# Starting a pipelined decoder layer before its weights and tables are prepared

### Which function is being tuned?

```python
x = layernorm(x + rwkv(x))            # token shift mix, k, v, r projections, a recurrence over time, Wo
x = layernorm(x + cross_attn(x, ctx)) # 16 heads of 16, 77 context rows, rms norm and rope on q and k
x = layernorm(x + ffn(x))             # both activations and weights quantised, inner size 1024
def weight_quant(w):
    scale = 1.0 / clip(mean(abs(w)), 1e-5)
    return clip(round(w * scale), -1, 1) / scale
```

### Which lines change?

SP issues `vec`, `x_t` of batch 0 and the three weights WK, WR, WV first, then the rest; the tokens of batch 1 come after all the weights. The three FFN weights have a staging tile each (`hid`, `hid_int`, and four fifths of `p_t`) and a semaphore each, and are loaded without a wait in between. `schedule` gets a function `warm`, which each engine calls ahead of each unrolled step. In it:

- GpSimd, ahead of step 1, fills and makes masks and unit matrices, then the rope tables by six products with broadcast operands. Only constants remain ahead of step 0.
- VectorE, ahead of step 1, sums the three FFN weights; ahead of step 2 it gets the three means and reciprocals at once and rounds `wd`; ahead of step 3 it rounds `wu` and `wg`.
- PE starts once the three weights are in, waits for masks and the other weights ahead of step 1, multiplies the three column sums at once ahead of step 2, and waits for the integers ahead of step 4.
- SP waits for the masks ahead of step 2.

```diff
-        stage = hid[:, :, :].rearrange("p j n -> p (j n)")
-        stage2 = hid_int[:, :, :].rearrange("p j n -> p (j n)")
+        stages = [hid[:, :, :].rearrange("p j n -> p (j n)"), hid_int[:, :, :].rearrange("p j n -> p (j n)"),
+                  p_t[:, 0:4, :, :].rearrange("p q s t -> p (q s t)")]
...
             for i in range(2 * first):
+                warm(i)
                 step(i // 2, i % 2)
...
+            sp.dma_start(vec[:, :, :], vecs).then_inc(vec_loaded, 16)
+            sp.dma_start(x_t[0][:, :, 1:1 + T], xt_v[0]).then_inc(xt_loaded[0], 16)
+            for n in (WK, WR, WV):
+                load_weight(n, rwkv_w_loaded)
+            sp.dma_start(x_tok[0][:, :, :], x_v[0]).then_inc(x_loaded[0], 16)
+            sp.dma_start(ctx_t[0][:, :, :], ctx_v[0]).then_inc(ctx_loaded[0], 16)
+            for n in (WO, XQ, XK, XV, XO):
+                load_weight(n, w_loaded)
+            load_inputs(1)
...
             for n, (w, t) in enumerate(((wg, G), (wu, G), (wd, INNER // P))):
-                if n:
-                    sp.wait_ge(dve_setup, 4 * n)
...
+                sp.dma_start(stages[n].rearrange("p (t n) -> p t n", t=t),
+                             w.rearrange("(t p) n -> p t n", p=P)).then_inc(stage_loaded[n], 16)
...
-            pool.wait_ge(w_loaded, 16 * 16)
-            for j in range(J):
-                for h in range(HEADS):
-                    pool.tensor_tensor(out=qa_t[:, j, h, :], in0=ropeq[:, 0, j, :], in1=nw[:, 0, :], op=ALU.mult)
...
+            def rope_tables():
+                pool.wait_ge(rope_loaded, 16 * 8)
+                for j in range(J):
+                    for n, dst, w in ((0, qa_t, nw), (1, qb_t, nw_sw)):
+                        pool.tensor_tensor(out=dst[:, j, :, :], in0=ropeq[:, n, j, None, :].broadcast_to([P, HEADS, DH]),
+                                           in1=w[:, 0, None, :].broadcast_to([P, HEADS, DH]), op=ALU.mult)
...
+            def warm(i):
+                if i == 1:
+                    matrices()
+                    rope_tables()
...
-            pe.wait_ge(pool_setup, 5)
-            for n in range(3):
-                pe.wait_ge(dve_setup, 1 + 4 * n)
-                mm(pt[:, n:n + 1], ones[:, :], wsum[:, n:n + 1], start=True, stop=True).then_inc(sums_ready, 1)
-            pe.wait_ge(dve_setup, 13)
+            pe.wait_ge(rwkv_w_loaded, 16 * 3)
+
+            def warm(i):
+                if i == 1:
+                    pe.wait_ge(pool_setup, 4)
+                    pe.wait_ge(w_loaded, 16 * 5)
+                if i == 2:
+                    pe.wait_ge(dve_setup, 1)
+                    mm(pt[:, 0:3], ones[:, :], wsum[:, :], start=True, stop=True).then_inc(sums_ready, 1)
+                if i == 4:
+                    pe.wait_ge(dve_setup, 6)
...
+            def weight_sums():
+                for n in range(3):
+                    dve.wait_ge(stage_loaded[n], 16)
+                    last = v.tensor_reduce(out=wsum[:, n:n + 1], in_=stages[n], axis=AX, op=ALU.add,
+                                           apply_absolute_value=True)
+                last.then_inc(dve_setup, 1)
...
+            def warm(i):
+                if i == 1:
+                    weight_sums()
+                if i == 2:
+                    weight_scales()
+                    weight_integers(2, 0)
+                if i == 3:
+                    weight_integers(1, 1)
+                    weight_integers(0, 2)
+                if i == 4:
+                    dve.wait_ge(dve_setup, 6)
...
             def ln_stats(i, b):
+                wait(dve, veps_ready[i], b)
```

More of the change, by code:

```diff
@@ L196, in build @@
         w_loaded = sem("w_loaded")
-        stage_loaded = sem("stage_loaded")
+        rwkv_w_loaded = sem("rwkv_w_loaded")
+        rope_loaded = sem("rope_loaded")
+        stage_loaded = [sem(f"stage_loaded{i}") for i in range(3)]
         pool_setup = sem("pool_setup")
+        consts_ready = sem("consts_ready")
+        tables_ready = sem("tables_ready")
         dve_setup = sem("dve_setup")
@@ L351, in store, with load_weight, load_inputs @@
                 sp.dma_start(out_v[b], outb[p][:, :, :]).then_inc(stored[p], 16)
-            sp.dma_start(vec[:, :, :], vecs).then_inc(vec_loaded, 16)
-            for i in range(2):
+            def load_weight(n, ready):
+                sp.dma_start(w_sb[:, n, :, :], wts[n].rearrange("(g p) o -> p g o", p=P)).then_inc(ready, 16)
+            def load_inputs(i):
                 sp.dma_start(x_t[i][:, :, 1:1 + T], xt_v[i]).then_inc(xt_loaded[i], 16)
@@ L440, in _ @@
-            for j in range(J):
-                for h in range(HEADS):
-                    pool.tensor_tensor(out=qa_t[:, j, h, :], in0=ropeq[:, 0, j, :], in1=nw[:, 0, :], op=ALU.mult)
-                    pool.tensor_tensor(out=qb_t[:, j, h, :], in0=ropeq[:, 1, j, :], in1=nw_sw[:, 0, :], op=ALU.mult)
-            for h in range(HEADS):
-                pool.tensor_tensor(out=ka_t[:, h, :], in0=ropek[:, 0, :], in1=nw[0:S, 1, :], op=ALU.mult)
-                last = pool.tensor_tensor(out=kb_t[:, h, :], in0=ropek[:, 1, :], in1=nw_sw[0:S, 1, :], op=ALU.mult)
@@ new lines, in rope_tables @@
+            def rope_tables():
[4 more added lines that the diff above has]
+                                           in1=w[:, 0, None, :].broadcast_to([P, HEADS, DH]), op=ALU.mult)
+                for n, dst, w in ((0, ka_t, nw), (1, kb_t, nw_sw)):
+                    last = pool.tensor_tensor(out=dst[:, :, :], in0=ropek[:, n, None, :].broadcast_to([S, HEADS, DH]),
+                                              in1=w[0:S, 1, None, :].broadcast_to([S, HEADS, DH]), op=ALU.mult)
+                last.then_inc(tables_ready, 1)
+                pool.wait_ge(tables_ready, 1)
@@ L1004, in ln_aggregate @@
             def ln_aggregate(i, b):
-                dve.wait_ge(dve_setup, 13)
+                dve.wait_ge(consts_ready, 1)
                 dve.wait_ge(stats_ready[i], b + 1)
-                wait(dve, veps_ready[i], b)
                 for j in range(J):
```

141 lines of the change are left out of this document (68 added, 73 removed).

### Where does the old version spend its time?

How to read it: one execution, slowest core, us unless ns; L and a number is a source line. 1 busy time by engine, 2 the same in 40 slices (tenths; PEclk the granted TensorE clock), 3 DMA queues, 4 the chain that set the end, 5 groups by cost and what they waited for, 6 DMA issues and landing times. The chain is left out here.

```text
span 1417.0 us, 22885 instructions
## 1 busy us (share of the span) xinstructions
PE 1198.8 (85%) x6438; PEld 934.8 (66%) x6470; DVE 1081.4 (76%) x2453; ACT 828.8 (58%) x1453; POOL 750.8 (53%) x1294
## 2 busy tenths in 40 slices
PE   0255999999999999989999999999999999998874
PEld 0234677777776777767777777777777777776652
DVE  0667887888887887878978777878878888788533
ACT  0033466666666566656666666657666566666545
POOL 7036555666565565655555455655555555566400
PEclk9987898898898898988989888988989899899985
DMA  4100001001110101001110110001111001100000
GB/s 125 59 16 20 19 20 28 13 20 28 27 28 25 28 27 27 19 19 25 27 28 25 28 27 27 13 21 28 27 26 27 28 27 27 28 13 11 11 8 15
DMA packets 83117, 37.07 MB, mean 26 GB/s; under 512 B 54838, under 2 KB 82486, under 8 KB 82998
## 3 DMA queue, kind: packets, MB, share of 16 engines
q1 hardware_dynamic: 82997, 35.56, 9.4%
HBM read 24.62 MB, written 8.39 MB: 23 GB/s over the span
## 5 line engine op out<-in xcount | busy, mean ns | idle before, releaser
L860 PE MATMUL pb<-q_t,k_blk 128*128 128x256 f32 (+1 forms) x640 | 185.1, 390 | 17.1 <-ACT m_t L666 12.3
L872 PE MATMUL pb<-v_blk,p_t 128*128 128x34 f32 (+2 forms) x1280 | 171.8, 301 | 8.3 <-ACT p_t L674 8.3
L872 PEld LDWEIGHTS pb<-v_blk,p_t 128*128 128x128 f32 (+1 forms) x1280 | 168.5, 216 | 14.8 <-ACT p_t L674 7.4
L524 POOL TENSOR_TENSOR k_blkb<-kt,head_mask 128x1232 bf16<-128x1232 f32 x32 | 84.4, 2639 | 114.9 <-ACT kt L644 114.9
L860 PEld LDWEIGHTS pb<-q_t,k_blk 128*128 128x128 f32 (+1 forms) x640 | 97.5, 186 | 71.3 <-ACT m_t L666 27.3
L648 ACT ACTIVATE gate_silu<-pg,gate_scale 128x512 f32<-128x512 f32 x128 | 88.2, 689 | 91.9 <-PE pu L898 91.9
L1201 DVE TENSOR_REDUCE m_pad<-pb 128x4 bf16<-128x308 f32 x256 | 116.7, 467 | 24.4 <-PE pb L841 24.2
L546 POOL TENSOR_TENSOR dx<-x_t 128x512 f32<-128x512 f32 x32 | 34.8, 1088 | 181.8 <-DMA x_t<-xt 151.2
L679 ACT ACTIVATE hid_int<-hid,magic_p,hid_scale 128x1024 f32<-128x1024 f32 x64 | 75.9, 1234 | 78.3 <-DVE hid_scale L1163 78.2
L1017 DVE SCALAR_TENSOR_TENSOR mix<-dx,vec,x_t 128x256 f32<-128x256 f32 x192 | 114.4, 636 | 0.0
L1139 DVE TENSOR_TENSOR hid<-gate_silu,pu 128x512 f32<-128x512 f32 x128 | 87.3, 682 | 35.1 <-ACT gate_silu L648 34.8
(11 more groups left out here) (169 smaller groups left out, 3271.8 us busy)
## 6 DMA issues: line engine op xcount, KB each, us to landing
x_t<-xt SPq DMA_DIRECT2D x32, 256.0 KB, 2.8
x_tok<-x SPq DMA_DIRECT2D x32, 256.0 KB, 3.0
out<-outb SPq DMA_DIRECT2D x32, 256.0 KB, 2.1
ctx_t<-ctxt SPq DMA_DIRECT2D x32, 77.0 KB, 2.2
w_sb<-wts SPq DMA_DIRECT2D x8, 256.0 KB
v_blk<-v_sb SPq DMA_DIRECT2D x128, 9.6 KB
hid<-wg SPq DMA_DIRECT2D x1, 1024.0 KB, 7.8
hid<-wu SPq DMA_DIRECT2D x1, 1024.0 KB, 4.9
```

The source lines that it names most:

```text
L524: last = pool.tensor_tensor(out=dst[:, :, :].rearrange("p g (h s) -> p g h s", h=HG), in0=kt[:, :, None, :].broadcast_to([P, G, HG, S]), i ...
L860: mm(dst, k_blk[p][:, g, cols], q_t[p][:, g, :], start=True, stop=False)
L872: last = mm(pb[j][:, c0:c0 + NHEAD[n] * VW], p_t[0:k, q, s, j * P:(j + 1) * P], v_blk[p][0:k, g, n, 0:NHEAD[n] * VW], start=q == 0 and s == 0,
```

### How long did it take before?

| quantity | value |
|---|---|
| device time, median of 3 runs (lowest, highest) | 1414.39 us (1411.46, 1417.27) |
| span of the profiled execution | 1417.0 us (1417.04) |
| its own time | the run of 1417.27 us, 0.23 above its span |
| PE busy | 1198.8 us, 85% |
| VectorE busy | 1081.4 us, 76% |
| ScalarE busy | 828.8 us, 58% |
| GpSimd busy | 750.8 us, 53% |
| mean granted clock of PE | 0.884 of full speed |

### What did the forecast say?

The filling steps were taken as bound by a chain of waits between engines, not a full engine. Terms 35.9 - 4.8 - 8.2 = 22.9 us off the median 1414.39 gave 1391.5 us, range 1386 to 1399.

### Faster or slower?

Faster: a run takes 1.6% less time than it did.

The changed kernel takes 1392.12 us (median of 4 runs, 1388.84 to 1396.36) against 1415.83 us for the kernel before in the same comparison (4 runs, 1411.46 to 1419.66): ratio 0.984, 95% interval 0.9809 to 0.9871, so 23.7 us less where 22.9 were forecast. A second series of six runs gave 1392.74 us, ratio 0.9842 (0.9818 to 0.9866), against 1413.91 us for 11 runs of the kernel before.

What follows compares the result with a forecast made beforehand.

Steps and rivals of the forecast that it cites:

- (b): Ahead of step 1: VectorE's three weight sums end at 28.7 instead of 64.64 us, a gain of 35.9 us.
- (c): GpSimd's six table products ahead of step 1: end at about 24 us, hidden, with some 6 us of cover.
- (d): Step 1 itself: unchanged at 12.6 us, effect 0.
- (e): Ahead of step 2: PE's sum, means and reciprocals, and three passes of one weight add 4.8 us.
- step 2 itself: Step 2 without its added work: no term, only +-2 us for PE running slow or fast in filling steps.
- (f): Ahead of step 3: six passes, 7.5 us, plus GpSimd collisions, less a covered pause and shorter stall: costs 8.2 us.
- (a): Step 0: its projection is done by 12 us and is not what step 1 waits for.
- turns in full: Rival: passes ahead of step 3 alternate fully with GpSimd, costing 14.5 instead of 8.2; 1397.8 us, chance 0.15.
- slow loads: Rival: weight loads run at 153 GB/s, so sums end at 36.6; gain 15, 1399.4 us, chance 0.07.
- cheap passes: Rival: collisions ahead of step 3 cost nothing and the later stall shrinks; gain 29, 1385 us, chance 0.12.
- the loop's rhythm: Rival: loop steps lengthen from 39.75 towards 41.97 us, up to 1447 us; chance 0.06 of slower than before.
- missed wait: Rival: an overlooked wait holds step 2 until all weights are quantised; about 1410 us, chance 0.03.

Runs made afterwards that it cites:

- reductions: Changed kernel with six sums of 2048 columns replacing the six passes ahead of step 3, `wu` and `wg` filled with ones: 1391.66 us (one run).
- all ahead: Changed kernel with every preparation put back ahead of step 0, keeping three staging tiles, loads without waits and six table products: 1398.89 us.
- moved with PE busy: The moved passes kernel plus five fp32 multiplications into an unused bank in front of PE's first transposes: 1388.77 us.
- spread: The in pauses kernel with staging tiles permuted and passes moved so that no place holds over two: 1368.83 us.
- changed again: The changed kernel measured once more with no edit: 1392.74 us, ratio 0.9842 to the kernel before.
- 96 products: Changed kernel with the rope tables made by 96 products of 16 columns instead of six of 256, same place: 1392.55 us (one run).
- double sums: Changed kernel with each of VectorE's three weight sums done twice: 1396.28 us (one run).
- in pauses: Changed kernel with sums and passes moved into pauses of steps 1 to 4, and rope tables between denominator and numerator: 1370.97 us.
- PE busy: Changed kernel with 26 fp32 multiplications into an unused bank behind PE's sum ahead of step 2: 1391.12 us (one run).
- moved passes: Changed kernel with the six passes ahead of step 3 put into step 2, behind the state scan of batch 1: 1383.59 us.

### Why was the prediction right, point by point?

The time, the direction and the mechanism hold: 23.7 us against 22.9. That it is so close is partly luck, as the errors of the terms have both signs: at the load of batch 3 they are +0.7, +0.2, +0.5, -1.7 and +1.6 us in the first profile. The terms, each with what it measured at the milestones (first profile, second in brackets):

| step | forecast | measured |
|---|---|---|
| (b) head of step 1 | 28.7, gain 35.9 | 28.05 (28.11), gain 36.6 |
| (c) tables | end at 24, hidden, 6 us of cover | end at 21.7; 8.50 us wait behind them |
| (d) step 1 | 0 | 12.4 (12.8) against 12.6: +0.2 (-0.2) |
| (e) ahead of step 2 | -4.8 | -4.3 (-4.4) |
| step 2 itself | 0, within the +-2 for PE's clock | -1.7 (+0.3) |
| (f) six passes | 7.5 and 2 to 3 for collisions, less 1.6 behind them: -8.2 | 8.35, less 1.8 behind them: -6.6 (-6.6) |
| sum, load of batch 3 | 22.9 | 24.2 (25.6) |

(a) was right: the projection ran from 6.74 to 10.5 and nobody waited for it. (b) erred by 0.65 us on the safe side: the first weight landed 0.3 us earlier than was taken, and the other two, 2.10 MB in the 5.52 us behind it, came at 380 GB/s, a little faster than the stretches of 338 and 366 from which they were reckoned.

(f) is the term with the wrong parts. I charged VectorE 2 to 3 us for collisions with GpSimd; it paid 0.9, on the first pass only (2.20 instead of 1.29 us). GpSimd paid the rest: each of its small operations waited for one pass, 1.2 instead of 0.25 us, and there it cost nothing, since the `num` that ends this chain waits for VectorE. So "turns in full", the -14.5 to which the prediction took the rule of the Trainium skill ("SBUF — State Buffer", "Who interferes with whom"), came out wrong in its price and not in its mechanism. The exclusion is there, as the reductions show; but VectorE's row of passes hands the delay to the engine with the slack. I had priced it as a delay of VectorE.

The prediction misread the row of 6.53 us. It said that the first of the two `d_old` passes, started inside `kr`, did not show the exclusion. Taken by itself, the first is the one that does:

```profile
112.23 6.27 DVE L1044 TENSOR_SCALAR d_old<-z,vec 128x256 f32<-128x256 f32 x1
```

It stood through the rest of `kr`, `num` and both `k_blk`, and the second ran behind them in 0.34 us. But the conclusion of (f), that such a pass does not run while GpSimd's operations follow each other, holds for one order of arrival alone. In the changed kernel one `d_old` ended at 90.20, between `num` and the first `k_blk`, the other at 92.47, between the two `k_blk`; only `rec_neg` (2.74 us) was left to end behind them.

The stall behind the passes shrank by 0.95 us, not 0.6. Over the twelve profiles the pairing is clean: where `num` follows `kr` without a gap (before, all ahead, moved with PE busy, spread), the two `d_old` last 6.53 to 6.54 us, and VectorE gets from the end of `d_cur` to the end of `rw` in 8.79 us; where `num` must wait for `d_cur` (1.21 us in the changed kernel), they last 3.52 to 3.53 us, and it takes 7.84. About half of the difference is that GpSimd's row ends 6.16 instead of 6.65 us behind `d_cur`, the other half that one instruction less is left behind it. Why VectorE gets its turns in one case and not in the other is not shown.

What was not in the sum is the cost of PE's clock in step 2. It was in the range as 2 us, and it is of that size, 1.4 us between two profiles of the same kernel. Here too the twelve profiles pair cleanly: where PE paused 0.17 to 0.82 us ahead of its first transposes (before, changed again, 96 products, double sums, reductions, in pauses, moved with PE busy), the queries took 1.99 us or less, where it paused 1.56 to 2.59 us (changed, all ahead, PE busy, spread, moved passes) 3.50 to 3.78 us; and filling the pause restored the clock. The pause is itself partly chance: the sooner PE's clock rose in the projections before, the longer it waits for the norm.

One assumption was off without harm: I took the profiled execution of before as the run of 1417.27 us, 0.23 outside its span. The changed kernel's profiled run lies 1.7 us outside its span (1388.84 and 1387.1), so that of before was probably not among the three runs shown. The forecast went by a difference and did not need it.

The rivals: slow loads are out by the landings; the cheap passes came half true (0.9 instead of 2 to 3 us, and 1.8 given back); the loop's rhythm did not lock, with 39.61 against 39.75 us per step; no missed wait held step 2, whose scan came at 44.78 where 46 was said. From the load of batch 5 to the end of the span the kernels need between 1201.3 (moved passes) and 1214.8 us (in pauses), without relation to what the edits did: this scatter is why changes of a few microseconds show in the markers and not in the medians.

### What carries over to other kernels?

Work put ahead of the second step of a pipeline stops the pipeline just as it did ahead of the first: here the early start was worth about 6 of 21 us. Taking away the wait it ran into (the sums of weights still on their way) and moving sums and passes into pauses was worth another 22, of which the first scan shows 17. Before a preparation is interleaved, look in each engine's queue for the pauses of the filling steps, and put it there. That smaller pieces help is not shown: spread came earlier at scan b2 and no earlier at the load of batch 3.

A collision of two engines should be charged to the one that waits, and then be asked who waits for that one. And a gain ahead of a stall that another engine times is partly taken back there, so read the next stall before promising it.

### What did the runs show of the hardware?

- VectorE's passes over 2048 fp32 columns with scalar operands (1.23 us each) and GpSimd's small products took turns: GpSimd's went from 0.25 to 1.2 us. VectorE's sums over the same 2048 columns (2.2 us) left them at 0.24. A GpSimd row without gaps (`kr`, `num`, two `k_blk`) held one VectorE operation of 0.34 us for 6.27 us in the kernel before; where `num` came behind a gap, as in the changed kernel, VectorE got one operation in between each two of GpSimd's.
- PE's granted clock fell to half (1.2 of 2.4 GHz) behind a pause of 2.59 us, and the stretch from 64 to 78 us ran at 0.51 on average; five multiplications in the pause (2.3 us) kept it at 0.98, and three groups of eight multiplications took 1.9 to 2.0 instead of 3.5 to 3.8 us.
- Three 1 MB loads queued at once moved at 380 to 419 GB/s over stretches of 3 us, and the second and third at 380 from landing to landing. The 338 of the earlier trace rows is a single load with its start and end inside the stretch; its fullest microsecond (50 to 51 us) showed 387, and that of the load before it (40 to 41 us) 418. Queued loads gain by having no gap in between.
